# Negated score maxima as one more row of the stacked queries, instead of selector products

### What does this kernel compute?

```python
# stage a
scores = einsum('bhid,bhjd->bhij', Q, K) / sqrt(8)
scores = scores + lambda_attn * einsum('bhie,bhje->bhij', einsum('bhid,hde->bhie', tanh(Q), J), tanh(K))
probs = softmax(where(causal, -inf, scores))
out = einsum('bhij,bhjd->bhid', probs, V)
# stages b and c: softmax(masked Q K^T / sqrt(8)) V
# afterwards: top-2 of 8 experts, gelu(x w1) w2, weighted sum
```

### What does the change do?

SEL and its loads go, and so do the sixteen products of SH a tile. Instead each half of the key stack gets a row of ones (row 49 in stage a, row 63 in stages b and c), and GpSimd issues for each tile a transfer of 4 KB that copies the 16 rows of SH into the row of the same number of the query stack, in the columns of that tile (16 pieces of 256 bytes). `scores_by_key` takes one row more in its eight products a half, and waits for the transfer (`sd`) where it waited for VectorE's copy (`sh`). `scores_by_query` does not read the row. negmax becomes a dense 128 x 128 tile. In GpSimd's order the transfer stands behind the copies to Vc and before `fill`.

```diff
--- before.py
+++ after.py
@@ -233,10 +233,10 @@
 
         QA = [sb(f"QA{i}", [P, SL, C * P], F16) for i in range(2)]
         KA = [sb(f"KA{i}", [P, SL, C * P], F16) for i in range(2)]
-        SEL = sb("SEL", [P, SL, P], F16)
+        unit = sb("unit", [P, P], F16)
         SH = [sb(f"SH{i}", [P, P], F16) for i in range(2)]
         Vc = [sb(f"Vc{i}", [P, H, 32]) for i in range(2)]
-        negmax = sb("negmax", [P, 2, HALF + HG], F16)
+        negmax = sb("negmax", [P, P], F16)
         PR = sb("PR", [P, H, P])
         OTs = sb("OTs", [P, 2 * P])
         rsum = sb("rsum", [P, HG, G])
@@ -317,7 +317,7 @@
 
 
 
-        ATT = ("mx mtr sh s_m s_t e pv v oc ott o otr ot wo xb x rc").split()
+        ATT = ("mx mtr sh sd s_m s_t e pv v oc ott o otr ot wo xb x rc").split()
         PROJ = ("st mv ve rs ln2 rs2 hid xn tr xt pq pk pv pj f_q f_k f_tq f_tk raw tan "
                 "hi_q lo_q hi_k lo_k hi_tq lo_tq hi_tk lo_tk w_q w_k w_tq w_tk v9 cin").split()
         att = {n: sem("t_" + n) for n in ATT}
@@ -327,14 +327,15 @@
 
 
             def __init__(self, name, number, rows, depth, tanh, acc):
+                self.shift = depth
                 self.name, self.rows, self.depth, self.tanh, self.acc = name, rows, depth, tanh, acc
                 self.before, self.chunks = number * T, number * NC
                 self.p, self.t = proj, att
 
         loaded = [sem(f"loaded{i}") for i in range(2)]
         SA = Stage("a", 0, rows=6 * HD, depth=6 * HD + 1, tanh=True, acc=X)
-        SB = Stage("b", 1, rows=3 * HD, depth=HALF, tanh=False, acc=X)
-        SC = Stage("c", 2, rows=3 * HD, depth=HALF, tanh=False, acc=HID)
+        SB = Stage("b", 1, rows=3 * HD, depth=HALF - 1, tanh=False, acc=X)
+        SC = Stage("c", 2, rows=3 * HD, depth=HALF - 1, tanh=False, acc=HID)
         s_first, s_later, s_x, s_maski = (sem(n) for n in ("s_first", "s_later", "s_x", "s_maski"))
         s_x2, s_xc2 = sem("s_x2"), sem("s_xc2")
         s_setup, s_maskT, s_mcopy, s_vis = sem("s_setup"), sem("s_maskT"), sem("s_mcopy"), sem("s_vis")
@@ -350,10 +351,11 @@
         A = {n: sem("all_" + n) for n in "z tr xt xl up ga gh gl dn ev ad hs wh ws gate".split()}
         A_w = [sem(f"all_w{x}") for x in range(ED)]
         s_cols, s_swap = sem("s_cols"), sem("s_swap")
-        s_sel, s_zb = sem("s_sel"), sem("s_zb")
+        s_zb = sem("s_zb")
         s_back, s_sum = [sem(f"s_back{j}") for j in range(4)], sem("s_sum")
         s_xca = sem("s_xca")
         s_m = sem("s_m")
+        s_unit = sem("s_unit")
         s_steps, s_narrow, s_wide = sem("s_steps"), sem("s_narrow"), sem("s_wide")
         s_edge, edged = sem("s_edge"), [sem(f"edged{i}") for i in range(2)]
         padded = [sem(f"padded{i}") for i in range(2)]
@@ -367,7 +369,7 @@
                   ("ones", ones[:]), ("order", order[:]), ("trash", trash[:]), ("rows", rows[:]),
                   ("desc", rt["desc"][:]), ("base", rt["base"][:])]
 
-        N_LATER = len(LATER) + 4
+        N_LATER = len(LATER)
 
         block = ctx.enter_context(nc.Block())
 
@@ -385,12 +387,12 @@
             sp.dma_start(X[:, 2 * C:], a["x"][:, 2 * C:]).then_inc(s_x2, 16)
             for name, place in LATER:
                 sp.dma_start(place, a[name]).then_inc(s_later, 16)
-            sp.wait_ge(s_sel, 1)
-            for i in range(2):
-                for u in range(2):
-                    sp.dma_start(SEL[HALF * i:HALF * i + H, HG * u:HG * u + HG],
-                                 a["pick"][0:H, 2 * u + i]).then_inc(s_later, 16)
             sp.dma_start(maski[:], a["mask"]).then_inc(s_maski, 16)
+            sp.wait_ge(s_unit, 1)
+            for b in range(2):
+                for row in (SA.shift, SB.shift):
+                    sp.dma_start(KA[b][row:row + HALF + 1:HALF].rearrange("r s (t n) -> r (s t) n", n=P),
+                                 bc(unit[0:2], 1, [2, SL * C, P])).then_inc(edged[b], 16)
 
             def clear(e):
 
@@ -421,10 +423,10 @@
                 wait_apart(sp, s.t["s_t"], 2 * C * (n - 1))
                 if s.name == "b" and c < 2:
                     for i in range(2):
-                        sp.dma_start(KA[b][HALF * i + s.rows:HALF * i + HALF].rearrange("r s n -> r (s n)").bitcast(F32),
-                                     ZB).then_inc(padded[b], 16)
-                        sp.dma_start(QA[b][HALF * i + 6 * HD:HALF * i + HALF].rearrange("r s n -> r (s n)").bitcast(F32),
-                                     ZB[0:HALF - 6 * HD]).then_inc(padded[b], 16)
+                        sp.dma_start(KA[b][HALF * i + s.rows:HALF * i + s.shift].rearrange("r s n -> r (s n)").bitcast(F32),
+                                     ZB[0:s.shift - s.rows]).then_inc(padded[b], 16)
+                        sp.dma_start(QA[b][HALF * i + 6 * HD:HALF * i + s.shift].rearrange("r s n -> r (s n)").bitcast(F32),
+                                     ZB[0:s.shift - 6 * HD]).then_inc(padded[b], 16)
                 for side, (dst, src) in enumerate(((QA[b], stack[s.name][0]), (KA[b], stack[s.name][1]))):
                     wait_apart(sp, s.t["s_t"], 2 * C * (n - 1) + 2 * side + 2)
                     for i in range(2):
@@ -749,14 +751,10 @@
                     masks(tile.s, u, 1)
                 for hh in range(HG):
                     for i in range(2):
-                        own = slice(HALF * i, HALF * i + rows)
-                        pe.matmul(BK[2 * u + i][:, hh * P:(hh + 1) * P], KA[tile.buf][own, HG * u + hh, at],
-                                  QA[tile.buf][own, HG * u + hh, at], start=opens and hh == 0, stop=False)
-                for hh in range(HG):
-                    for i in range(2):
-                        own = slice(HALF * i, HALF * i + HALF)
-                        last = pe.matmul(BK[2 * u + i][:, hh * P:(hh + 1) * P], SEL[own, HG * u + hh, :],
-                                         SH[tile.par][own, :], start=False, stop=closes and hh == HG - 1)
+                        own = slice(HALF * i, HALF * i + rows + 1)
+                        last = pe.matmul(BK[2 * u + i][:, hh * P:(hh + 1) * P], KA[tile.buf][own, HG * u + hh, at],
+                                         QA[tile.buf][own, HG * u + hh, at], start=opens and hh == 0,
+                                         stop=closes and hh == HG - 1)
                 if not closes:
                     last = masks(tile.s, u, 1, start=False)
                 last.then_inc(tile.s.t["s_t"], 1)
@@ -776,7 +774,7 @@
                     if front.k == 0:
                         pe.wait_ge(loaded[front.buf], 64 * front.loads)
                         if front.s.name == "a" and front.chunk < 2:
-                            pe.wait_ge(edged[front.buf], 64)
+                            pe.wait_ge(edged[front.buf], 96)
                         if front.s.name != "a" and front.chunk < 2:
                             pe.wait_ge(padded[front.buf], 64 if front.s.name == "b" else 128)
                     wait(pe, t["e"], 2 * front.n - 3)
@@ -800,13 +798,13 @@
                 if mid:
                     if front:
                         pe.wait_ge(t["mx"], 2 * front.n + 1)
-                    pe.wait_ge(t["sh"], mid.n + 1)
+                    pe.wait_ge(t["sd"], 16 * mid.n + 16)
                     scores_by_key(mid, 0)
                 fill(1)
                 if front:
                     pe.wait_ge(t["mx"], 2 * front.n + 2)
                     wait(pe, t["sh"], front.n)
-                    pe.transpose(mT, negmax[:].rearrange("p i c -> p (i c)")[:, 0:P], ident16[:]).then_inc(t["mtr"], 1)
+                    pe.transpose(mT, negmax[:], ident16[:]).then_inc(t["mtr"], 1)
                 if mid:
                     scores_by_key(mid, 1)
                 fill(2)
@@ -1198,7 +1196,7 @@
             nc.vector.memset(half[:], -0.5)
             nc.vector.memset(onesT[:], 1.0).then_inc(R["lgc"], 1)
             nc.vector.memset(negmax[:], 0.0)
-            nc.vector.memset(SEL[:], 0.0).then_inc(s_sel, 1)
+            nc.vector.memset(unit[:], 1.0).then_inc(s_unit, 1)
             for v in Vc:
                 last = nc.vector.memset(v[:], 0.0)
             last.then_inc(s_zf, 1)
@@ -1370,7 +1368,8 @@
             def maxima(tile, u):
                 t = tile.s.t
                 dve.wait_ge(t["s_m"], 2 * tile.n + u + 1)
-                nc.vector.tensor_reduce(negmax[:, :, SL * u:SL * u + HG],
+                into = negmax[:, 0:H].rearrange("p (i c) -> p i c", i=2)
+                nc.vector.tensor_reduce(into[:, :, HG * u:HG * u + HG],
                                         BP[u][:].rearrange("p (i h n) -> p i h n", i=2, h=HG), AX.X, ALU.max,
                                         negate=True).then_inc(t["mx"], 1)
 
@@ -1394,6 +1393,7 @@
                                             ALU.mult).then_inc(t["o"], 1)
                 if front:
                     dve.wait_ge(t["mtr"], front.n + 1)
+                    wait(dve, t["sd"], 16 * (front.n - 1))
```

(5 more changed lines are left out.)

### What does the profiler show before the change?

One profiled execution on the slowest core, in us unless ns is written; L12 is line 12 of the kernel. 1 busy time (PEld: TensorE's weight loads), 2 busy tenths in 40 slices (PEclk: granted clock), 3 DMA queues, 4 the chain that ended last, 5 costly groups with the idle time before them and its releaser, 6 DMA issues.

```text
span 949.8 us, 29776 instructions
## 1 busy us (share of the span) xinstructions
PE 810.5 (85%) x11984; PEld 535.3 (56%) x11984; DVE 633.7 (67%) x1619; ACT 489.9 (52%) x837; POOL 360.2 (38%) x599
## 2 busy tenths in 40 slices
PE   3499999999999999999859999999679889799930
PEld 2266666666666665655436666666436666476730
DVE  3366666666666666565267888777487888798814
ACT  2256566655545544544125655555246665787700
POOL 4432332343323333211155545222047771047770
PEclk9789999999999999999889999999779999899985
DMA  6775555665524444332543333330201112223117
GB/s 188 153 171 117 109 132 119 145 146 136 145 66 116 119 119 118 95 97 64 126 125 96 103 103 100 98 97 19 89 23 52 45 49 72 85 76 107 46 50 273
DMA packets 73747, 99.53 MB, mean 105 GB/s; under 512 B 12304, under 2 KB 62672, under 8 KB 69904
## 3 DMA queue, kind: packets, MB, share of 16 engines
q1 hardware_dynamic: 68112, 87.33, 34.9%
q0 software_dynamic: 3968, 8.20, 2.6%
q10 hardware_dynamic: 1536, 2.16, 0.8%
HBM read 50.72 MB, written 47.33 MB: 103 GB/s over the span
## 4 chain that ended last, share of the span: by engine, by line
PE 63%; DVE 14%; ACT 7%; issue 6%; DMA 4%; POOL 3%; SPq 1%; POOLq 0%; ACTq 0%; DVEq 0%
PE BO L769 9%; PE BP L723 7%; PE BP L753 6%; PE BP L737 6%; DVE negmax L1373 4%; PE BP L758 4%; PE BW L825 4%; PE PJ L605 3%; PE PJ L626 3%; PE BW L798 3%; PE PJ L613 2%; POOL YE L1723 2%; DVE X L1459 2%; PE PJ L591 2%; PE PJ L877 1%
## 5 line engine op out<-in xcount | busy, mean ns | idle before, releaser
L1072 ACT ACTIVATE PR<-BP 128x1024 f32<-128x1024 f32 x192 | 197.9, 1031 | 108.9 <-PE BP L758 79.3
L1373 DVE TENSOR_REDUCE negmax<-BP 128x8 f16<-128x1024 f32 x192 | 229.3, 1222 | 35.3 <-PE BP L723 19.8
L769 PE MATMUL BO<-PR,Vc 128*32 128x128 f32 x3072 | 124.2, 280 | 1.9 <-ACT PR L1072 1.0
L769 PEld LDWEIGHTS BO<-PR,Vc 128*32 128x32 f32 x3072 | 72.6, 109 | 33.2 <-issue 17.1
L1406 DVE TENSOR_TENSOR X<-BW,X 128x128 f32<-128x128 f32 x64 | 18.7, 292 | 104.7 <-PE BW L825 104.7
L737 PE MATMUL BP<-KA,QA 64*128 64x128 f16 (+1 forms) x1536 | 77.2, 221 | 11.1 <-DMA swaps_b<-masks_b 7.0
L753 PE MATMUL BP<-QA,KA 64*128 64x128 f16 (+1 forms) x1536 | 77.1, 220 | 0.6 <-DVE negmax L1373 0.6
L758 PE MATMUL BP<-SH,SEL 64*128 64x128 f16 x1536 | 75.4, 218 | 0.0
L1715 POOL DMA_INDIRECT XE<-Z,sidx x64 | 66.9, 1046 | 19.5 <-issue 18.9
L1081 ACT COPY OTs<-BO 128x256 f32<-128x256 f32 x96 | 35.8, 373 | 74.3 <-PE BO L769 74.3
L1608 POOL TENSOR_SCALAR ve<-mv 128x4 f32<-128x4 f32 x24 | 5.5, 229 | 173.3 <-DVE mv L1259 173.3
(11 more groups left out here) (327 smaller groups left out, 2074.3 us busy)
## 6 DMA issues: line engine op xcount, KB each, us to landing
QA<-qstack_a SPq DMA_DIRECT2D x16, 384.0 KB
KA<-kstack_a SPq DMA_DIRECT2D x16, 384.0 KB
XE<-hid SPq DMA_DIRECT2D x6, 650.0 KB, 5.2
arena<-XE SPq DMA_DIRECT2D x6, 650.0 KB, 5.0
YE<-hid SPq DMA_DIRECT2D x6, 640.0 KB, 4.9
QA<-qstack_b SPq DMA_DIRECT2D x16, 192.0 KB
KA<-kstack_b SPq DMA_DIRECT2D x16, 192.0 KB
QA<-qstack_c SPq DMA_DIRECT2D x16, 192.0 KB
```

Source lines behind the costliest of these rows:

```text
L769: last = pe.matmul(pvT[32 * hh:32 * hh + 32, (g // GS) * P:(g // GS + 1) * P], Vc[tile.par][:, h, :], PR[:, h, :], start=(g % GS == 0), st ...
L1072: nc.scalar.activation(PR[:, SL * u:SL * u + SL, :].rearrange("p h n -> p (h n)"), BP[u][:], ACT.Exp).then_inc(t["e"], 1)
L1373: nc.vector.tensor_reduce(negmax[:, :, SL * u:SL * u + HG], BP[u][:].rearrange("p (i h n) -> p i h n", i=2, h=HG), AX.X, ALU.max, negate=T ...
```

### How fast was the old version?

| | |
|---|---|
| median of 3 runs | 946.53 us (943.96 to 947.43) |
| the profiled execution's own time | 951.61 us |
| its span in the trace | 949.8 us |
| TensorE (PE) busy | 810.5 us, 85% |
| VectorE (DVE) busy | 633.7 us, 67% |
| ScalarE (ACT) busy | 489.9 us, 52% |
| GpSimd (POOL) busy | 360.2 us, 38% |
| chain that ended last | PE 63%, DVE 14%, ACT 7%, issue 6%, DMA 4%, POOL 3% |
| mean granted TensorE clock | 0.945 of full speed |

### What happened to the run time?

Slower: a run takes 6.9% more time than it did.

The changed kernel takes 1012.56 us (1006.83 to 1023.88, 5 runs) against 946.53 us (943.73 to 948.28, 5 runs). The ratio is 1.0686, 95% interval 1.0639 to 1.0733. The profiled execution took 1012.56 us with a span of 1010.8 us, so its trace holds 61.0 us more than that of before (949.8 us).

The account below looks back on a forecast made before the run. TensorE was taken to set the pace through the three attention stages. 61 us saved, less 10 for the maxima wait, 10 for stage c and 4 for short ScalarE waits, gave 37 us: 910 us, range 890 to 940 us.

Parts of the forecast that it names:

- strongest slower case: All three stages: transfer queues behind stack loads, lands some 1.2 us later; stalls cost about 67 us, giving 966 us; slower 0.12.
- The products' saving, 0.64 us a tile at most, less what waits swallow: TensorE, attention stages: sixteen fewer matmuls save 0.64 us a tile, 61 us over 96 tiles, before deductions for waits.
- For 32 tiles TensorE already waits for the maxima, 15.6 us: Before the transpose of the maxima: TensorE already waits for VectorE, so earlier arrival only lengthens the wait, minus 10 us.
- Stages a and b have a longer step and should hide the transfer: Path from SH to the next step's products, stages a and b: the transfer, estimated at 3.3 us, should be hidden.
- GpSimd is mostly free by then: GpSimd, when issuing the new transfer: mostly free; its present transfers take it 1.0 us and land 2.3 us after issue.
- Stage c, short by 0.3 us in each of 32 tiles, 10 us: Stage c, next step's products: 3.0 us of room against a 3.3 us transfer, 0.3 us short in 32 tiles, minus 10 us.

### Why was the prediction wrong?

The forecast was 910 us (890 to 940), and 966 us for its strongest slower case. Measured were 1012.56 us against 946.53 us.

**The main cause: TensorE at half clock in the first attention stage, behind short stops that the change brought.** Of the 61 us that the trace grew, 47.4 us lie in stage a, which went from 197.6 to 245.0 us while its granted clock fell from 0.98 to 0.76. In that stage TensorE waited for the new transfer 14.7 us in 13 places, up to 1.9 us each; behind five of them the clock fell within 2 us. In one case a wait of 1.16 us was followed by some 20 us at 1.2 GHz, in which a step took 9.4 to 9.6 us instead of 6.4 to 6.8, with TensorE busy without a gap for 10 us of it. As an estimate, 245.0 x 0.24 = 59 us of full clock were not granted, against 197.6 x 0.02 = 4 us before; 59 - 4, plus 14.7 us of waits, less 31 x 0.42 = 13 us for the products, gives 57 us, of the size of the 47.4 measured and above it (it takes TensorE as the limit all through).

The stops had two sources: the new transfer, landing late beside the loads of the query and key stacks, and VectorE, held up by GpSimd's subtractions for the low f16 parts (the splits), which the new wait in GpSimd's order had delayed. With the splits put ahead of that wait the kernel was 2.7% slower than before the change, where it had been 6.9%. With the stack loads held back until the transfer had landed it was 5.1% slower. With both it was 3.2% slower: the waits for the transfer shrank to 0.7 us in stage a, but the key stack came late instead (13.6 us in 7 places), and the clock fell during or within 2 us of six of those seven stops, to 0.50 for 9 us behind one of 1.88 us. So it is not the transfer's traffic alone that brings the fall. With all sixteen products kept beside the transfer and GpSimd's new order the kernel was 6.0% slower; there TensorE waited for VectorE 11.5 us in stage a, not for the transfer, and the clock was 0.88. The Trainium skill, "TensorE: Matmul & The Clock Gate", section "HAM oscillation — how this bites in real kernels", describes a matmul kernel in which a wait for a transfer in every tile throttles the array anew and each next tile starts at the lower clock. There a wait is some 3 to 5 us long. These traces agree in kind, but here waits of 1.2 to 1.9 us stood right ahead of falls, and eight of the 13 waits for the transfer had no fall right behind them.

Where the reasoning went, point by point:

- **The products' saving, 0.64 us a tile at most, less what waits swallow: right in kind, a little large.** (A chunk is four tiles whose stacks are loaded together.) With GpSimd's splits put first, the four steps of a chunk of stage b take 5.80, 5.86, 6.33 and 6.30 us where they took 6.03, 6.43, 6.76 and 6.77: 0.42 us a tile, and 0.22 us where no projections run beside them. The forecast counted 0.53 us a tile after the part that waits for the maxima. In stage c next to nothing was saved: without late transfers (the run with the loads held back) it took 171.4 us, against 172.0 before the change.
- **"For 32 tiles TensorE already waits for the maxima, 15.6 us": right in kind, read too high.** That line adds idle time ahead of matmuls and ahead of weight loads; the matmuls themselves waited 5.5 us in 9 places. The same line after the change is 24.9 us in 46 places, 9.3 us in 18 of them ahead of matmuls, so the earlier arrival did lengthen this wait.
- **"Stages a and b have a longer step and should hide the transfer": this step failed.** The landing was taken from transfers of the last part of the kernel, 2.3 us, when no stack is loaded, and 1.0 us of issue was added to it, which that figure already holds. The new transfer lands in 1.7 us at the least, but mostly in 4.8 to 5.7 us in two tiles of each four of stage a, where it is issued within 0.1 us of a load of 768 KB, and in about 3.6 us beside the smaller loads of stage b. The median would have been hidden; the two late tiles are what stops TensorE. That the loads are what delays it is shown by holding them back: the second tile of each chunk of stage a then landed in 1.7 us. The Trainium skill, "DMA: Bandwidth & Descriptors", section "Queues, rings and completion order", says that each DMA engine takes turns between the queues that have work, a whole packet at a time; the late landings beside loads agree, though no run here shows the order of the packets.
- **"GpSimd is mostly free by then": right for its time, wrong for its order; this step failed too, and mending it brought more.** The transfer stands ahead of the background work and waits for the turned maxima (SH), so GpSimd's splits, done early before, now start together with four normalisations of VectorE (`xn`). In stage b these took 1.41 us and now 3.92 us, until the splits had ended; the maxima came late, and one step in four of stage b went from 6.03 to 7.59 us. With the splits ahead of the transfer `xn` took 1.11 us, the step 5.80 us, and stage b 186.9 us instead of 200.1 us. That edit alone brought the kernel from 6.9% slower to 2.7% slower (975.98 us), more than half of the loss. By the Trainium skill, "SBUF — State Buffer", section "Who interferes with whom", VectorE in a mode that uses both ports and GpSimd exclude each other at a shared pair of SBUF ports; the trace agrees in that the one is held until the other is through.
- **Stage c, short by 0.3 us in each of 32 tiles, 10 us: near in size, by luck.** TensorE waited 6.7 us for the transfer there, in 9 tiles, and the stage grew by 6.3 us. A quiet landing of 1.7 us fits the 3.0 us of room; the waits come from landings of up to 4.4 us beside the loads, which the sum did not have. With the loads held back the stage took 171.4 us.
- **The slower case, a transfer queued behind the stack loads, 966 us, named one of the two causes and priced only the waits.** It left out the clock, and the splits.

What stays open: how the 47.4 us of stage a divide. The kernel that kept all sixteen products beside the transfer and its wait took 1003.36 us, with a clock of 0.88 in stage a, so the removed products are not needed for a loss of 56 us. But half clock was granted in some 24% of its stage a, against 48% in the changed kernel; whether the thinner stream of matmuls makes the clock fall more readily, or only the absence of the transfer's waits in that kernel kept it up, isn't settled. One thing speaks for the thinner stream. A wait of 0.83 us for ScalarE, which the kernel before has six times in stage a at full clock, stood 2.5 us ahead of two falls of the changed kernel, of 13.7 and 17.1 us (each time a wait of 1.3 to 1.5 us for the transfer had come 4 us earlier), and ahead of one fall of 13.7 us in the kernel with both edits, with only 0.21 us of another wait beside it. But in the kernel with the splits first one such wait, at 163 us, had no fall behind it. A kernel with neither stop, its loads moved one step earlier and the splits first, wasn't run.

### What carries over to other kernels?

A transfer put on the path between two engines has to be priced at its worst landing, beside the largest load that can start at the same moment, and not at the median of a quiet part: here 1.7 us at the least and up to 5.7 us beside a load of 768 KB. Where TensorE is the limit and its clock is full, a new stop can cost many times its length (1.16 us here, with 20 us at half clock behind it), so look at the granted clock of the stage before and count stops, not only the work removed. A new wait in an engine's instruction order moves everything behind it: list what it delays and what that will then run beside.

### What was not expected of the hardware?

- A stop of TensorE of 1.16 us in a busy stage was followed by about 20 us at 1.2 GHz, one of 1.88 us by about 10 us. Stops of the same length do not always have the same effect: in stage b of the changed kernel stops of 0.85 and 0.69 us, 1.1 us apart, left the clock at 1.00 at 325, 351 and 406 us and were followed by 6.8 and 3.4 us at 1.2 GHz at 377 and 432 us. The kernel before had six waits of 0.83 us in stage a with no fall behind them.
- VectorE's `xn` of 128x128 f32, 0.34 us at the median, took up to 3.15 us in stage b and 4.27 us in stage a while GpSimd ran two or three splits of 1.16 us one after the other: it was held not for one instruction of GpSimd but for the whole run of them.
- GpSimd issued the plain transfer of sixteen rows of 256 bytes in 0.6 us, and it landed 1.7 us after the start of its issue at the least, 6.2 us at the most.
